# Adjacency loads of four tiles in a ring of six slots, in place of two tiles in a ring of thirteen

## What was changed

A transfer brings four tiles (2 MB, a 16 KB run per partition), so that a block is two transfers, and the host lays the adjacency out to match. The ring has six slots of four tiles (24 tiles, 12 MB) in place of thirteen of two (26 tiles, 13 MB). TensorE and VectorE go on in pairs of tiles: pair n lies in slot n // 2 % 6, and each pair waits for the transfer that brings its slot. SyncE issues load n when both pairs of load n - 6 have been read, and counted where they are.

```diff
@@ -16,7 +16,7 @@
 HALF = BLK // 2
 QT = KT // 2
 PAIRS = KT // 2
-RING = 13
+RING = 6
 EPS = 1e-5
 W3 = 3 * F
 
@@ -109,7 +109,7 @@
         def sem(name):
             return ctx.enter_context(nc.semaphore(name))
 
-        ring = sb("ring", [P, RING, 2, BLK])
+        ring = sb("ring", [P, RING, 4, BLK])
         cat = sb("cat", [P, NB * KT, W3])
         xres = sb("xres", [P, NB * GW])
         partial = sb("partial", [P, NB, HALF])
@@ -207,7 +207,7 @@
             pairs = [0]
 
             def tile_mm(out, weights, n, s, half, start):
-                return nc.tensor.matmul(out, weights, ring[:, n % RING, s, half * HALF:(half + 1) * HALF],
+                return nc.tensor.matmul(out, weights, ring[:, n // 2 % RING, n % 2 * 2 + s, half * HALF:(half + 1) * HALF],
                                         start=start, stop=False, skip_group_check=True)
 
             def stream(key, emit, between={}):
@@ -215,7 +215,7 @@
                     if c in between:
                         between[c]()
                     n = PAIRS * LOAD[key] + c
-                    pe.wait_ge(ring_full[n % RING], 16 * (n // RING + 1))
+                    pe.wait_ge(ring_full[n // 2 % RING], 16 * (n // 2 // RING + 1))
                     for s in range(2):
                         mm = emit(key[2], n, s, 2 * c + s)
                     mm.then_inc(pair_read, 1)
@@ -478,8 +478,8 @@
                 row = key[1]
                 for c in range(PAIRS):
                     load, done = PAIRS * LOAD[key] + c, PAIRS * TALLY[key] + c
-                    dve.wait_ge(ring_full[load % RING], 16 * (load // RING + 1))
-                    tiles = ring[:, load % RING].rearrange("p s r -> p (s r)")
+                    dve.wait_ge(ring_full[load // 2 % RING], 16 * (load // 2 // RING + 1))
+                    tiles = ring[:, load // 2 % RING, load % 2 * 2:load % 2 * 2 + 2].rearrange("p s r -> p (s r)")
                     if key == OPENS[row] and c == 0:
                         nc.vector.tensor_scalar(tally[:, row], tiles, 0.0, None, ALU.not_equal).then_inc(counted, 1)
                     else:
@@ -707,16 +707,16 @@
 
             load_x(FIRST[0])
             load_x(FIRST[1])
-            for n in range(PAIRS * len(ORDER)):
-                _, row, col = ORDER[n // PAIRS]
+            for n in range(len(ORDER) * PAIRS // 2):
+                _, row, col = ORDER[2 * n // PAIRS]
                 if n >= RING:
-                    sp.wait_ge(pair_read, released[n - RING])
-                    if n - RING in tallied:
-                        sp.wait_ge(counted, tallied[n - RING])
+                    sp.wait_ge(pair_read, max(released[2 * (n - RING)], released[2 * (n - RING) + 1]))
+                    if 2 * (n - RING) + 1 in tallied:
+                        sp.wait_ge(counted, tallied[2 * (n - RING) + 1])
                 sp.dma_start(ring[:, n % RING].rearrange("p s r -> p (s r)"),
-                             adj_d[(row * NB + col) * PAIRS + n % PAIRS]).then_inc(ring_full[n % RING], 16)
-                if n % 2 == 1 and 2 + n // 2 < NB:
-                    load_x(FIRST[2 + n // 2])
+                             adj_d[(row * NB + col) * PAIRS // 2 + n % 2]).then_inc(ring_full[n % RING], 16)
+                if 2 + n < NB:
+                    load_x(FIRST[2 + n])
             for r in range(NB):
                 sp.wait_ge(out_step, 4 * r + 4)
                 sp.dma_start(out_d[:, r * GW:(r + 1) * GW], xres[:, r * GW:(r + 1) * GW]).then_inc(out_stored, 16)
@@ -735,10 +735,10 @@
 
         return np.ascontiguousarray(a.reshape(nb, 2, QT, P, f).transpose(3, 0, 2, 1, 4).reshape(P, -1))
 
-    adj = np.asarray(inputs["adj"]).reshape(nb, BLK, nb, PAIRS, 2, P)
+    adj = np.asarray(inputs["adj"]).reshape(nb, BLK, nb, PAIRS // 2, 4, P)
     arrays = {
         "x": node_major(np.asarray(inputs["x"])),
-        "adj": np.ascontiguousarray(adj.transpose(0, 2, 3, 5, 4, 1)).reshape(nb * nb * PAIRS, P, 2 * BLK),
+        "adj": np.ascontiguousarray(adj.transpose(0, 2, 3, 5, 4, 1)).reshape(nb * nb * PAIRS // 2, P, 4 * BLK),
         "w0": np.ascontiguousarray(inputs["L0_gnn_W"][0]),
         "w1": np.ascontiguousarray(inputs["L0_gnn_W"][1]),
         "w3": np.ascontiguousarray(inputs["L1_gnn_W"]),
```

## The computation

```python
deg = jnp.maximum((adj != 0).astype(jnp.float32).sum(-1), 1.0) ** (-0.5)
h = jnp.maximum(_layernorm(x), 0.0)
u = h
for k in range(2):
    u = jnp.tanh(jnp.concatenate([adj @ u, u], axis=1) @ W0[k])
x = x + u
h = jnp.maximum(_layernorm(x), 0.0)
x = x + jnp.maximum((h - deg[:, None] * (adj @ h)) @ W1 + b, 0.0)
```

## Where the time went without the edit

| | before |
|---|---|
| median of 3 runs | 1434.0 us (1432.29 to 1434.72) |
| the profiled execution's own time | 1433.87 us |
| its span in the trace | 1432.1 us |
| TensorE matmuls busy | 1405.1 us (98%) |
| VectorE busy | 711.7 us (50%) |
| moved by DMA | 542.04 MB, mean 379 GB/s |

### Profiler output for the unedited kernel

How to read it: one execution, slowest core, us unless ns; L and a number is a source line. 1 busy time by engine, 2 the same in 40 slices (tenths; PEclk the granted TensorE clock), 3 DMA queues, 4 the chain that set the end, 5 groups by cost and what they waited for, 6 DMA issues and landing times.

```text
span 1432.1 us, 11886 instructions
## 1 busy us (share of the span) xinstructions
PE 1405.1 (98%) x4976; PEld 554.8 (39%) x4976; DVE 711.7 (50%) x495; ACT 77.7 (5%) x118; POOL 37.6 (3%) x25
## 2 busy tenths in 40 slices
PE   6999999999999999999999999999999999999996
PEld 3433333433433343444433443434434433433332
DVE  5322423625905556849725563827527825543234
ACT  2200000000000000000001110000000000000000
POOL 2100000000000000000000000000000000000020
PEclk9999999999999999999999999999999999999999
DMA  9999999999969978949966999999899999999997
GB/s 369 420 422 421 421 421 421 422 390 422 421 268 411 415 316 360 421 157 380 361 231 257 391 400 392 365 358 422 343 382 421 373 346 423 420 421 409 404 422 319
DMA packets 76996, 542.04 MB, mean 379 GB/s; under 512 B 9360, under 2 KB 9360, under 8 KB 11408
## 3 DMA queue, kind: packets, MB, share of 16 engines
q1 hardware_dynamic: 76032, 541.10, 92.8%
q10 hardware_dynamic: 912, 0.20, 0.1%
HBM read 539.16 MB, written 2.10 MB: 378 GB/s over the span
## 4 chain that ended last, share of the span: by engine, by line
PE 93%; DMA 6%; DVE 1%; issue 0%; ACT 0%; POOL 0%; DVEq 0%; POOLq 0%
PE acc L210 60%; PE side L210 28%; DMA ring<-in_adj 5%; PE prod L268 2%; PE turned L262 1%; PE side L294 1%; PE acc L303 0%; PE prod L279 0%; DMA xres<-in_x 0%; PE side L303 0%; ACT cat L628 0%; POOL rstd L699 0%; DVE square L542 0%; DVE centred L539 0%; DVE xres L545 0%
## 5 line engine op out<-in xcount | busy, mean ns | idle before, releaser
L210 PE MATMUL acc<-ring,cat 128*128 128x512 f32 (+1 forms) x2752 | 915.4, 596 | 3.5 <-ACT cat L628 1.8
L487 DVE SCALAR_TENSOR_TENSOR tally<-ring,tally 128x2048 uint8<-128x2048 f32 x248 | 568.4, 2292 | 143.1 <-DMA ring<-in_adj 132.1
L210 PEld LDWEIGHTS acc<-ring,cat 128*128 128x128 f32 (+1 forms) x2752 | 362.9, 165 | 531.8 <-issue 522.4
L210 PE MATMUL side<-ring,cat 128*64 128x512 f32 (+1 forms) x1728 | 432.8, 595 | 2.9 <-DMA ring<-in_adj 2.8
L210 PEld LDWEIGHTS side<-ring,cat 128*64 128x64 f32 (+1 forms) x1728 | 145.5, 144 | 263.0 <-issue 257.2
L530 DVE TENSOR_TENSOR partial<-partial,side 128x512 f32<-128x512 f32 x35 | 24.0, 687 | 164.4 <-PE side L210 164.4
L484 DVE TENSOR_SCALAR tally<-ring 128x2048 uint8<-128x2048 f32 x8 | 9.8, 1227 | 121.4 <-DMA ring<-in_adj 121.3
L699 POOL TENSOR_TENSOR rstd<-var,minus_half 128x8 f32<-128x8 f32 x16 | 26.2, 1637 | 1317.7 <-DVE var L468 1317.7
L508 DVE TENSOR_TENSOR pre<-acc,partial 64x512 f32<-64x512 f32 x14 | 9.6, 689 | 98.1 <-PE acc L210 97.9
L500 DVE TENSOR_TENSOR pre<-acc,partial 64x512 f32<-64x512 f32 x12 | 8.3, 688 | 73.8 <-PE acc L210 73.6
L655 ACT ACTIVATE act_t<-pre 128x512 f32<-128x512 f32 x8 | 5.0, 629 | 530.4 <-DVE pre L500 530.4
(11 more groups left out here) (51 smaller groups left out, 178.1 us busy)
## 6 DMA issues: line engine op xcount, KB each, us to landing
ring<-in_adj SPq DMA_DIRECT2D x512, 1024.0 KB, 12.3
xres<-in_x SPq DMA_DIRECT2D x8, 256.0 KB, 16.1
out<-xres SPq DMA_DIRECT2D x8, 256.0 KB, 16.4
w<-in_w ACTq DMA_DIRECT2D x6, 16.0 KB, 8.3
w<-in_w ACTq DMA_DIRECT2D x2, 32.0 KB, 8.0
bias<-in_b ACTq DMA_DIRECT2D x1, 32.0 KB, 12.7
```

What stands on the lines that cost most here:

```text
L210: return nc.tensor.matmul(out, weights, ring[:, n % RING, s, half * HALF:(half + 1) * HALF], start=start, stop=False, skip_group_check=True)
L487: nc.vector.scalar_tensor_tensor(out=tally[:, row], in0=tiles, scalar=0.0, in1=tally[:, row], op0=ALU.not_equal, op1=ALU.add).then_inc(cou ...
```

## A guess before measuring

Transfers were taken to bound the kernel at both ends, TensorE in the middle. The sum was 1434.0 + 3.7 + 2.5 + 1.9 - 4.4 = 1437.7 us, predicted as 1438 us, range 1427 to 1450.

## Timing with the edit

Slower: a run takes 0.64% more time than it did.

The changed kernel takes 1443.0 us (median; 1442.12 to 1444.21) against 1434.35 us before: 1.0064 of it, with an interval of 1.0049 to 1.0079, 8.7 us slower. The profiled execution took 1442.12 us, its span is 1440.3 us, 8.2 us more than the 1432.1 us of before.

The account below looks back on a forecast made before the run.

Parts of the forecast that it names:

- Slower, by the grain: Whole kernel: 8.1 us lost to coarser slots outweighs 4.4 us gained by a faster rate; chance of slower 0.53.
- The block held for its second pass: Near 100 us: two free slots where five pairs were free may stop the queue briefly; counted as nothing.
- TensorE waiting for 2 MB instead of 1: At the wait ending near 197 us: TensorE waits for 2 MB to land, about 2.5 us lost.
- The ring's lag of one to two MB: Near 1181 us, where the ring was last full: loads run one to two MB further behind, about 3.7 us lost.
- one more pair after the last landing: At the end: TensorE has two pairs left instead of one after the last landing, 1.9 us more.
- the queue bound the kernel, nearly without a gap, from 1181 us on: At the end: transfers run nearly without a gap until the last one, so some 240 us go by the queue's rate.
- A rate that rises by 1%: Over 437 us at both ends: fewer, longer runs lift the queue's rate by an estimated 1%, gaining 4.4 us.

## Afterwards

### Why the prediction had the direction right and the loss too small

**Slower, by the grain: right.** I had put the price of slots of four tiles above the gain of longer runs, and the kernel became 8.7 us slower (1443.0 against 1434.35 us) where I had 3.7. My sum, 1437.7 us, left out the cost of the blocks held for a second pass, and with that cost taken out the changed kernel does take 1437.6 us. That the two agree so closely is partly luck: of the terms behind the sum, the 2.5 us near 197 us stood in the wrong place, and the gain of longer runs was too small.

**The block held for its second pass: counted as nothing, and the main cause.** TensorE reads a diagonal block a second time one block later, and its slots stay taken until then. I had seen that the held diagonal block leaves only two slots where five pairs were free, said that this may stop the queue briefly near 100 us, and priced it at zero. It leaves the queue short of loads at the first rows, near 110 us (334 GB/s over 8 us, 420 before) and 210 us (299 against 420), and puts TensorE back at four successive rows. The lag, by which the same ScalarE instruction starts later than in the kernel before, grows from -0.4 us at 101 us to 4.6 us at the end of the fifth row of blocks (471 us), and none of it is given back. When the second pass reads the block read just before it, so that the diagonal block's slots are free at once, the changed kernel takes 1437.6 us, 5.4 us less; the same edit to the kernel before gives 1434.1 us against 1434.5 us, nothing. So the hold together with slots of four tiles makes 5.4 of the 8.7 us.

It is not the smaller ring: with twelve slots of two tiles, 24 tiles as in the change, the kernel takes 1436.7 us and loses nothing at the rows. Nor is it one of the two grains alone: when slots are only refilled by four tiles, or TensorE only waits for four tiles to land, each by itself on 8 KB runs, the lag in the middle is 1.5 and 3.0 us, and with both 8.6 us. Of that the held rows add 0.0, 0.8 and 6.2 us; the rest stands at the end of the first row, at 97 to 99 us, before any second pass.

**TensorE waiting for 2 MB instead of 1, 2.5 us near 197 us: wrong place.** The changed kernel's chain of waits has no wait for a transfer that ends there, and the lag was 1.1 us, part of the first step above; its first two short waits end at 127 and 227 us. Landing by four tiles does cost: by itself, on the same 24 tiles in 8 KB runs, it adds 2.4 us of lag (3.0 against 0.6), but most of it by 98 us and the rest at the held blocks, and not at one wait near 197 us.

**The ring's lag of one to two MB and one more pair after the last landing, 3.7 and 1.9 us: about right.** Twelve slots in place of thirteen cost 2.4 us between the last tanh and the end. In the changed kernel the last landing comes 6.5 us later (1427.7 against 1421.2 us), 1.9 us on top of the 4.6 it already had, net of the faster queue; the matmuls after it take 3.68 us in place of 1.96. Together that is 3.6 us; in runs of 8 KB, without the faster queue, the end costs 4.9 us (13.5 of the span less 8.6 of lag), where I had 5.6. But I had read the slices too coarsely for where the end begins: I let the queue bound the kernel, nearly without a gap, from 1181 us on, while the lag is the same 4.6 us from 471 us to the last tanh at 1337 us. Stretches of 8 us of the kernel before (engines, clock, DMA share, GB/s) show it fall to 351 GB/s as late as 1340 us:

```profile
1336.00:1344.00 8.00, 8.00 (x54) 2.89 (x52) 4.83 (x11) 1.68 (x3) 0.18 (x1) 1.00 0.97 351
1344.00:1352.00 8.00, 8.00 (x40) 2.77 (x38) 1.85 (x4) 0.58 (x1) 1.46 (x1) 1.00 1.01 426
```

so, as I read it, only the last 77 us or so run by the queue's rate, and not 240.

**A rate that rises by 1%, worth 4.4 us: too small.** It rose from 421 to 428 GB/s, 1.7%; I had called 420 to 423 GB/s the highest rate there is. With the same four-tile transfers cut back into 8 KB runs the rate is 421 again and the kernel takes 1449.1 us; the longer runs are worth 6.1 us. By the two traces, whose spans differ by 5.3 us, they earn 2.0 us by the end of the first row at 97 us (a lag of 0.3 us with them, 2.4 without), 2.0 us more at the held blocks (where it grows by 4.3 and by 6.2 us), which I had not looked for, and 1.3 us at the end, each to within about the microsecond that a single trace carries.

So the two sides were both short: the grain costs 1449.1 - 1434.5 = 14.6 us where I had 8.1, and the runs give back 6.1 where I had 4.4.

### What to carry to other kernels

Before slots of a ring are made larger, look for data that is held in the ring: count the slots that can still be filled during the longest hold, in units of the new slot, and compare the time of filling them with the length of the hold. Lengthening the runs and coarsening the slots are two changes: the longer run gave 6.1 us here, and loading, waiting and refilling by four tiles took about twice that (12.4 us, from 1436.7 to 1449.1, on 24 tiles in 8 KB runs). A stretch of slices that all look saturated can hide holes, so the start of a stretch bound by transfers is to be read in steps of a few microseconds.

### What the runs showed of the hardware

A run of 16 KB per partition moves faster than one of 8 KB: 427 to 429 against 420 to 422 GB/s, whether the 8 KB runs came in 512 transfers of 1 MB or 256 of 2 MB. Over 16 engines that is 311.3 ns for 8 KB (at 421 GB/s) and 612.5 ns for 16 KB (at 428), so twice the first less the second, about 10 ns, is an estimate of what one more run costs. The load queue counts each run as one packet: with the same 2 MB transfers it has 71,936 packets in 8 KB runs and 39,168 in 16 KB runs, 32,768 fewer, as many as there are fewer runs. "DMA: Bandwidth & Descriptors" in the Trainium skill, under "Why small descriptors are slow (HBM only)", gives a fixed cost of about 3 cycles for each packet; at the 850 MHz that the page has for the fabric this is an estimate of 3.5 ns. The direction agrees with the traces, and the measured cost of a run is about three times that.

Also unexpected: the two grains, release and landing by four tiles, cost 0.9 and 2.4 us of lag separately and 8.1 us together. Stopping the queue for a moment (322 GB/s over 8 us near 108 us, when only the refill went by four tiles) cost TensorE nothing that can be seen as long as it could start on each megabyte as it landed: the lag was 1.5 us before it and 1.5 us behind it.
